# ViT layer with a top-2 expert stage: plain partial and final writes in place of scatter-adds, tiles of two halves

## The diff under test

The two records of a token go to lists of two kinds: that of its lower expert and that of its higher one. The first 36 tiles take the lists of lower experts, start from the residual, which ScalarE makes from the record (mean and 1 + deviation are stored in it), and write the row plainly to a DRAM buffer `partial`, at the place of the token's other record. The last 36 tiles take the lists of higher experts, load those partial rows, and write the finished rows to `out`. Each tile consists of two halves of 256 records with an expert each, so ScalarE copies two w1 a tile, first products take 256 rows a time and GELU 256 columns. VectorE weighs and adds in one instruction. The stage before stores no residual, and the tables of experts and places have an entry for each half.

```diff
-        def weigh(i, j):                                  # ScalarE
-            act.wait_ge(share_here, own(i, j))
-            wait(act, added[j], OPENED + ADDS * i if lives(i, j, -STEPS) else 0)
-            for c in range(TILES):
...
-                ins = act.activation(y_sb[:, j, c, :], y_full[:, c, :], ACT.Copy, scale=share[:, j, c:c + 1])
+        def residual(i, j):                               # ScalarE, first 36 tiles
+            act.wait_ge(x_loaded[j], 32 * (i + 1))
+            wait(act, y_done, own(i, j, -STEPS))
+            for c in range(TILES):
+                ins = act.activation(begun_with[:, j, c, :], x_in[:, j, c, 0:D], ACT.Identity,
+                                     bias=x_in[:, j, c, AT_MEAN:AT_MEAN + 1], scale=x_in[:, j, c, AT_KEEP:AT_KEEP + 1])
+            ins.then_inc(residual_done, 1)
...
-            act.activation(w1_sb[:, j % 2, :], every[:, bass.ds(e, 1), 0:SIDE]...)
+            for h in range(2):
+                e = expert(act, i, j, h)
+                act.activation(w1_sb[:, j % 2, h, :], every[:, 0, bass.ds(e, 1), :]...)
...
-            for f in range(KC):
-                act.activation(hidden(j)[:, f, :], hidden(j)[:, f, :], ACT.Gelu, ...)
+            for h in range(2):
+                e = expert(act, i, j, h)
+                for f in range(KC):
+                    rows = hidden(j)[:, f, h * HALF:h * HALF + HALF]
+                    act.activation(rows, rows, ACT.Gelu, ...)
...
+        def weigh(i, j, second):                          # VectorE
+            if is_second(i, j, second):
+                dve.wait_ge(partial_loaded[j], 32 * (i + 1 - TURNS // 2))
+            else:
+                dve.wait_ge(residual_done, own(i, j))
...
+                ins = dve.scalar_tensor_tensor(y_sb[:, j, c, :], y_full[:, c, :], share[:, j, c:c + 1],
+                                               begun_with[:, j, c, :], ALU.mult, ALU.add)
...
-                        mm = pe.matmul(hidden(j)[:, f, :], w[:, h, k, f * P:(f + 1) * P], x[:, o, k, :], ...)
+                for half in range(2):
+                    rows = slice(half * HALF, half * HALF + HALF)
...
+                            mm = pe.matmul(hidden(j)[:, f, rows], w[:, h, k, f * P:(f + 1) * P], x[:, o, k, rows], ...)
...
-                    out, bass.IndirectOffsetOnAxis(ap=row_of[:, j, c:c + 1], axis=0),
-                    y_sb[:, j, c, :], None, compute_op=ALU.add).then_inc(added[j], 16)
+                    dst, bass.IndirectOffsetOnAxis(ap=row_of[:, j, c:c + 1], axis=0),     # partial, then out
+                    y_sb[:, j, c, :], None).then_inc(written[j], 16)
...
+    def load_partial(sp, i, j):                           # last 36 tiles, two turns ahead
+        wait(sp, y_done, own(i, j, -STEPS))
+        due = nc.values_load(due_of[0:1, bass.ds(STEPS * i + j - NA, 1)], ...)
+        sp.wait_ge(first_landed, due)
+        for h in range(2):
+            first = record(sp, i, j, h, START_A)
+            sp.dma_start(begun_with[:, j, halves(h), :], partial[bass.ds(first, HALF)]...)
...
-            def residual(i, j):                           # ScalarE, first stage
-                    ins = act.activation(r_sb[:, j, c, :], h1[:, c, 0:D], ACT.Identity, bias=shift[:, c:c + 1],
-                                         scale=keep[:, c:c + 1])
-            def store_r(i, j):                            # SyncE, first stage: r_sb to out
+            def keep_residual(tiles, turn_no, j):         # VectorE, first stage
+                dve.reciprocal(deviation[:, T], rstd[1][:, T]).then_inc(kept, 1)
+                dve.tensor_copy(rec[:, j, T, AT_MEAN:AT_MEAN + 1], moments[1][:, T, 0:1])
+                dve.wait_ge(kept, 2 * turn_no + 1)
+                dve.tensor_scalar(rec[:, j, T, AT_KEEP:AT_KEEP + 1], deviation[:, T].unsqueeze(2), 1.0, None, ALU.add)
```

More of the change, by code:

```diff
@@ L54 @@
 REC = D + 16
[L55 to L58, removed]
-STEPS = 4
-NX = -(-NX // STEPS) * STEPS
-MIN_X = -(-2 * TOKENS // W)
-MOST = -(-TOKENS // W)
+AT_SHARE, AT_ROW, AT_PARTNER, AT_KEEP, AT_MEAN = D, D + 2, D + 3, D + 4, D + 5
+HALF = W // 2
+HC = HALF // P
+REGION = TOKENS + HALF
+MOST = -(-TOKENS // HALF)
+STEPS = 4
+KIND = (TOKENS + (E - 1) * (HALF - 1)) // HALF
+KIND = -(-KIND // (2 * STEPS)) * 2 * STEPS
+NA = KIND // 2
+SPARE = KIND - -(-TOKENS // HALF)
+LISTS = E - 1
+assert SPARE == LISTS
+START_A = LISTS * REGION + SPARE * HALF
+NX = 2 * NA
+TURNS = NX // STEPS
 SCATTERS = 16 * 2 * TILES
-ADDS = 16 * TILES
-OPENED = 16
+WRITES = 16 * TILES
 FIRST = 2 * STEPS
 FIRST_FROM = 28
-assert (FIRST_FROM - 1) * W * 2 >= FIRST * W + E * (W - 1)
-PADS = 16 * (NX - MIN_X + 2 + -(-(NX - MIN_X) // 2) + E)
+assert (FIRST_FROM - 1) * W >= 2 * FIRST * HALF + E * (HALF - 1)
 Tokens = namedtuple("Tokens", "sync tensor scalar vector gpsimd")
-Experts = namedtuple("Experts", Tokens._fields + ("high_weights", "low_weights", "load", "load_b2", "transposes", "high_x",
-                                                  "low_x", "open_adds"))
+Experts = namedtuple("Experts", Tokens._fields + ("high_weights", "low_weights", "load", "load_b2", "transposes",
+                                                  "high_x", "low_x"))
 def vit_kernel(nc, x_fm, pos_fm, dense_w, dense_b, bias_cols, cls_rows, wq, wk, wv, router_fm, w1, b1_fm, w2, b2,
-               rope, mask, ident, iota, before, rows, cls_row, pad_row, starts, steps, numbers, adds_before, odd_rows, out):
-    assert NX - MOST > 0
-    records = nc.dram_tensor("records", [E * REGION + NX * W, REC], F32, kind="Internal").ap()
+               rope, mask, ident, iota, before, rows, cls_row, starts, steps, numbers, pads, out):
+    records = nc.dram_tensor("records", [2 * START_A, REC], F32, kind="Internal").ap()
+    partial = nc.dram_tensor("partial", [START_A + (LISTS + SPARE) * HALF, D], F32, kind="Internal").ap()
     top = ExitStack()
@@ L107, in vit_kernel @@
         cls_scattered, pads_stored = sem("cls_scattered"), sem("pads_stored")
-        arrivals = [(s, SCATTERS * B) for s in scattered] + [(cls_scattered, 32), (pads_stored, PADS)]
-        r_stored, cls_stored = [sem(f"r_stored{j}") for j in range(NJ)], sem("cls_stored")
-        first_in_out = [(s, 16 * B) for s in r_stored] + [(cls_stored, 16), (pads_stored, 16 * (NX - MIN_X + 2))]
+        arrivals = [(s, SCATTERS * B) for s in scattered] + [(cls_scattered, 32)]
         raw_loaded, table_ready = sem("raw_loaded"), sem("table_ready")
         o_mm, placed = sem("o_mm"), sem("placed")
[L114 to L119, removed]
+        tokens = phase1(nc, sem, wait, pair, raw, expert_of, record_of, due_of, b1_sb, ident_sb, scattered, cls_scattered,
+                        pads_stored, raw_loaded, table_ready, o_mm, placed, records, partial, x_fm, pos_fm, dense_w, dense_b,
+                        bias_cols, cls_rows, wq, wk, wv, router_fm, w1, w2, b1_fm, rope, mask, ident, iota, before, rows,
+                        cls_row, starts, steps, numbers, pads)
+        experts = phase2(nc, top, sem, wait, pair, raw, expert_of, record_of, due_of, share, row_of, b1_sb, ident_sb,
+                         arrivals, pads_stored, table_ready, o_mm, placed, records, partial, b2, out)
         block = top.enter_context(nc.Block())
@@ L146, in _, with phase1 @@
             experts.gpsimd(pool)
[L149 to L152, removed]
+def phase1(nc, sem, wait, pair, raw, expert_of, record_of, due_of, b1_sb, ident_sb, scattered, cls_scattered, pads_stored,
+           raw_loaded, table_ready, o_mm, placed, records, partial, x_fm, pos_fm, dense_w, dense_b, bias_cols, cls_rows, wq,
+           wk, wv, router_fm, w1, w2, b1_fm, rope, mask, ident, iota, before, rows, cls_row, starts, steps, numbers, pads):
     ctx = ExitStack()
@@ L188, in phase1 @@
         by_sin = sb("by_sin", [P, 2, 2, W])
+        sb("experts_end", [P, 1920])
         iota_sb = sb("iota_sb", [P, E])
@@ L245, in phase1 @@
         place_of = sb("place_of", [P, NJ, 2, TILES], U32)
[L247 to L250, removed]
+        count = sb("count", [P, 2 * E])
+        base = sb("base", [P, 2 * E])
+        fuller = sb("fuller", [P, 2 * E, MOST])
+        halves_of = sb("halves_of", [P, 2 * E])
+        halves_to = sb("halves_to", [P, 2 * E])
         ones = sb("ones", [P, E])
-        past, past_blocks = (sb(name, [P, NX - FIRST, E]) for name in ("past", "past_blocks"))
-        short, early = (sb(name, [P, NB, E]) for name in ("short", "early"))
+        past, past_halves = (sb(name, [P, KIND, E]) for name in ("past", "past_halves"))
         used = sb("used", [P, E + 1])
@@ L256, in phase1 @@
         used_step = sb("used_step", [P, E])
[L257 to L277, removed]
+        first_f = sb("first_f", [P, 2 * FIRST])
+        first_at = sb("first_at", [P, 2 * FIRST])
+        expert_f = sb("expert_f", [P, KIND])
+        skipped = sb("skipped", [P, KIND])
+        real_expert = sb("real_expert", [P, KIND])
+        end_of = sb("end_of", [P, 2 * E], I32)
+        due_f = sb("due_f", [P, NA])
```

(200 more changed lines are left out.)

380 lines of the change are left out of this document (180 added, 200 removed).

## The program it belongs to

```python
h = patches(x + pos) @ dense_w + dense_b            # 16 images x 1024 tokens x 256
h = concat([cls_tok, h], axis=1)                    # 16 x 1025 = 16400 tokens
n = layernorm(h)
Q, K, V = rope(n @ W_Q), rope(n @ W_K), n @ W_V
h = h + ((Q @ K.T) * decay) @ V                     # causal decay 0.96875**(i-j), no softmax
t = layernorm(h)                                    # "tokens" of the expert layer
probs = softmax(t @ router_w.T)                     # 8 experts
rw, re = top_k(probs, 2); rw = rw / rw.sum()
moe = t + sum_e combine[:, e] * (gelu(t @ w1[e] + b1[e]) @ w2[e] + b2[e])
out = h + moe
```

## Where the time went without the edit

| | |
|---|---|
| median of 3 runs | 1445.42 us (1442.09 to 1445.49) |
| profiled execution | 1445.21 us, span 1443.4 us |
| PE, DVE, ACT, POOL busy | 1299.3, 1052.1, 729.9, 972.5 us |
| expert stage | about 850 us to the end |
| moved by DMA | 167.41 MB |

### Its profile

One profiled execution on the slowest core, in us unless ns is written; L12 is line 12 of the kernel. 1 busy time (PEld: TensorE's weight loads), 2 busy tenths in 40 slices (PEclk: granted clock), 3 DMA queues, 4 the chain that ended last, 5 costly groups with the idle time before them and its releaser, 6 DMA issues. The chain is left out here.

```text
span 1443.4 us, 28770 instructions
## 1 busy us (share of the span) xinstructions
PE 1299.3 (90%) x8082; PEld 1139.8 (79%) x8083; DVE 1052.1 (73%) x2994; ACT 729.9 (51%) x1401; POOL 972.5 (67%) x817
## 2 busy tenths in 40 slices
PE   6899999999999999999999967989989899989991
PEld 5688888888888888888888856878877788877781
DVE  3688989989898998989898997555555555555551
ACT  1233334242423324242433355878878787878771
POOL 1236656666665756666665664868888888888887
PEclk9899999999999999999999977999999999999995
DMA  4712313122231313122231246778888888888875
GB/s 168 273 45 72 111 62 118 60 97 83 75 104 64 116 60 111 69 86 94 74 107 64 97 166 219 142 128 147 147 147 145 140 145 146 148 147 148 145 106 64
DMA packets 99542, 167.41 MB, mean 116 GB/s; under 512 B 15488, under 2 KB 75696, under 8 KB 99120
## 3 DMA queue, kind: packets, MB, share of 16 engines
q0 software_dynamic: 53952, 73.47, 27.6%
q1 hardware_dynamic: 45552, 93.47, 21.0%
HBM read 67.13 MB, written 99.77 MB: 116 GB/s over the span
## 5 line engine op out<-in xcount | busy, mean ns | idle before, releaser
L1728 POOL DMA_INDIRECT out<-raw,row_of x288 | 447.5, 1554 | 111.2 <-issue 67.2
L1383 POOL DMA_INDIRECT records<-rec,place_of x256 | 270.0, 1055 | 114.9 <-issue 70.7
L1579 PE MATMUL pair<-every,g_hi 128*128 x1152 | 231.4, 293 | 52.9 <-DVE y_full L1685 51.8
L1579 PEld LDWEIGHTS pair<-every,g_hi 128*128 128x128 f32 x1152 | 188.4, 196 | 79.9 <-issue 79.6
L778 ACT ACTIVATE kt_sb<-pair,key_scale 128x256 f32<-128x256 f32 x128 | 50.2, 474 | 380.1 <-PE pair L557 380.1
L1560 PE MATMUL pair<-x_hi,w_sb 128*128 128x512 f32 x576 | 198.4, 405 | 5.6 <-issue 5.6
L1676 DVE TENSOR_TENSOR g_lo<-pair,g_hi 128x512 fp32r<-128x512 f32 x144 | 92.7, 686 | 129.5 <-ACT g_hi L1623 129.5
L1579 PE MATMUL pair<-every,g_lo 128*128 x576 | 166.0, 288 | 0.0
L1632 ACT ACTIVATE raw<-y_full,share 128x256 f32<-128x256 f32 x288 | 123.0, 497 | 58.4 <-DVE y_full L1685 58.0
L1685 DVE TENSOR_TENSOR y_full<-pair,b_sb 128x512 f32<-128x512 f32 x144 | 92.8, 686 | 59.9 <-issue 54.2
L590 PE MATMUL pair<-z_sb,q_sb 128*128 128x264 f32 x512 | 134.8, 386 | 0.0
(11 more groups left out here) (221 smaller groups left out, 3148.3 us busy)
## 6 DMA issues: line engine op xcount, KB each, us to landing
x_in<-records SPq DMA_DIRECT2D x72, 544.0 KB, 4.6
x_sb<-x_fm SPq DMA_DIRECT2D x32, 512.0 KB, 4.0
out<-r_sb SPq DMA_DIRECT2D x32, 512.0 KB, 3.5
records<-pad SPq DMA_DIRECT2D x15, 544.0 KB, 4.7
out<-raw,row_of POOLq DMA_INDIRECT x288
records<-rec,place_of POOLq DMA_INDIRECT x258, 2.5
raw<-w SPq DMA_DIRECT2D x16, 256.0 KB, 5.6
rope_sb<-rope SPq DMA_DIRECT2D x1, 2048.0 KB, 8.2
```

The costliest lines, as they stand in the source:

```text
L1383: pool.indirect_dma_start(records, bass.IndirectOffsetOnAxis(ap=place_of[:, j, n, c:c + 1], axis=0), rec[:, j, c, :], None).then_inc(scatt ...
L1579: mm = pe.matmul(dst, x[:, o, k, c * P:(c + 1) * P], w, start=(n == 0), stop=(n == 3 * KC - 1))
L1728: pool.indirect_dma_start(out, bass.IndirectOffsetOnAxis(ap=row_of[:, j, c:c + 1], axis=0), y_sb[:, j, c, :], None, compute_op=ALU.add).th ...
```

## Forecast, written ahead of the run

With GpSimd no longer pacing, ScalarE was to bound the first 36 tiles (+29 us), TensorE with VectorE the last 36 (-11); with -6 for the attention stage and start, +12 us gave 1457 us, range 1420 to 1490.

## On the chip

Change in run time: +2.2%.

The kernel after took 1475.94 us (median of 4 runs, 1470.28 to 1478.33) against 1443.76 us beside it: ratio 1.0218, 95% interval 1.0183 to 1.0254: slower, though the interval leaves open whether by more than 2%. A ratio compares fast executions alone: one that took over 1.5% longer than the fastest of its kernel is left out of it. The profiled run of after spans 1475.4 us, that of before 1443.4 us: 32.0 us more.

What follows compares the result with a forecast made beforehand.

Steps and rivals of the forecast that it cites:

- GpSimd drops out: Expert stage: plain writes cost GpSimd 1.06 us each, 5.5 us a tile with gaps instead of 7.41, so it stops pacing.
- the last 36 tiles near 7.1 us each, -11 us in all: Expert stage, no residual: ScalarE 5.7 us, TensorE with VectorE hold a tile near 7.1 us; 36 x -0.3 = -11 us.
- the first 36 tiles, +29 us: Expert stage: ScalarE paces, 7.8 us busy, about 8.2 us a tile with gaps and register loads; 36 x 0.8 = +29 us.
- residual: ScalarE, first 36 tiles: four activations a tile at 0.52 us each, +2.1 us a tile.
- GELU pieces: ScalarE, first 36 tiles: four of 256 columns at about 0.41 us instead of two of 512 at 1.21, +0.4 us.
- second copy: ScalarE, first 36 tiles: a second weight copy a tile, +1.06 us.
- the first stage and the start, -6 us: Attention stage, TensorE near full: loses ScalarE's residual, stores, some small vector work; fewer pads stored at the start; -6 us.

## Looking back

### Why the prediction was wrong

The forecast was +12 us (1457); it was +32 us (1475.9 against 1443.8). The range, 1420 to 1490, held it.

**The main cause.** The change freed GpSimd, which had paced the stage with four scatter-adds a tile (7.4 us), and closed a loop of latencies over three engines (TensorE, ScalarE, VectorE) that takes 15.8 us for two tiles. VectorE's four weighing instructions were put between the low half of g and the next b2 add, and the expert's number for each half is read into a register behind the waits that the loop passes. With the weighing alone moved up in VectorE's order, and no instruction added or dropped, the kernel took 1403.6 us, 72.4 us less than the change and 2.75% less than the kernel before. With only the two register reads (TensorE's and VectorE's) put ahead of their waits it took 1420.6 us; with only TensorE's, 1438.5 us.

**Right: GpSimd drops out.** A plain write was forecast at 1.06 us (four with their gaps are 5.6 us, not the 5.5 of the forecast) and holds GpSimd 0.96 us, and it then idles for VectorE.

**The step that failed: the last 36 tiles near 7.1 us each, -11 us in all.** I took the busy times of TensorE (6.7 us a tile) and ScalarE (5.7) and a small margin. No engine was full: a tile took 7.83 us with TensorE busy 87% of the time, and these tiles cost 14.8 us more than before. That is 26 us, more than the whole miss of 20 us; the end of the kernel went 8.8 us the other way. The new order in VectorE's queue and the place of the register reads were in the diff, and I priced neither. With the weighing moved, the same tiles take 6.85 us, near TensorE's own 6.6 us.

**Right in size by luck: the first 36 tiles, +29 us.** They cost 31.9 us more. I charged that to ScalarE at 8.2 us a tile. Its parts were right (residual 0.52 us an instruction, GELU pieces 0.40, second copy 1.0), but its instructions overlap: with the two register reads moved, ScalarE is busy all the time and does all of it in 7.24 us, less than the 7.48 us that these tiles took before. At that pace they would have cost about 9 us less, not 29 us more (an estimate, 36 x 0.24); measured with the reads moved, and the step at the tables still there, they cost 2.6 us more. With the residual left out altogether the kernel did not get faster but took 1512.6 us. What these tiles paid was the same loop, one step of 15.8 us while VectorE worked out tables, and a lower clock.

**Not foreseen: the clock.** In the kernel after, from 920 to 1040 us, the granted clock averages 0.90. In every other tile of that stretch TensorE stands for 2.2 us and more, then runs most of its second products with pairs of matmuls at 0.63 us where they take 0.40 us at 2.4 GHz, and the 4 us behind such a wait show a granted clock of 0.60, so for most of them the 1.2 GHz level (the row of these 4 us, the clock behind the five engines):

```profile
1013.50:1017.50 4.00, 3.99 (x21) 4.00 (x22) 3.19 (x9) 3.12 (x7) 1.80 (x2) 0.60 0.37 136
```

Tiles alternate 7.2 and 10.1 us there. Against the 7.9 us of the tiles behind it, the stretch costs about 10 us (an estimate, 16 tiles x 0.65). With TensorE's register read alone moved ahead of its waits, no wait of TensorE from 920 to 1130 us is over 1.7 us and the clock is 1.00, although TensorE still waits 6.4 us, just ahead of that window, while VectorE works out tables. With this table work moved from behind tile 2 to ahead of the stage TensorE waits 6.7 us there instead, and the alternation remained (1481.8 us). So such a stall alone is not enough, and the loop's waits keep the stretch up; what starts it is not shown. The page "TensorE: Matmul & The Clock Gate" of the Trainium skill, section "HAM oscillation — how this bites in real kernels", tells of a kernel whose waits, there for DMA, put TensorE back to the lower clock again and again; the trace agrees, with the 0.90 and the 0.60 above.

**Right in size: the first stage and the start, -6 us.** The first high copy of g came 5.8 us earlier; TensorE's first transposes of the stage were 3.4 us earlier. Which of the stores and small instructions left out gave this, no run took apart. **Left out: the end.** From the last tile's high copy of g to the end of the kernel it is 27.2 us instead of 36.0, 8.8 us less. GpSimd's shorter queue fits that: its scatter-adds ran back to back until 30.2 us behind that copy, its last plain write ends 20.3 us behind it. No run took it apart.

The page "Perfetto Trace Analysis" of the Trainium skill says in "Sequencer Loop" that an engine's sequencer puts engine instructions into a queue and executes control instructions in its own microcode. The trace agrees: VectorE's register reads stand as sequencer rows of 0.30 and 0.19 us in the chain, between the weighing and the b2 add.

### What to carry to other kernels

When a change relieves the engine that paces a pipelined loop, the next limit need not be an engine: go round the loop in each queue's order, add latencies and waits, and divide by the tiles it spans. A piece of work that nobody needs soon (here the weighing, whose result only goes out) belongs where its engine would stand idle anyway, as VectorE did for 0.9 to 1.5 us ahead of a low half of g, and not between two steps of the loop; a register read belongs ahead of the wait. The Trainium skill's "Perfetto Trace Analysis", in "Identifying the Most-Contended Engine", has the engine with the highest occupancy optimized first, and judges TensorE by its arithmetic and its weight loads. The weight loads were busy 84% of the time in the last 36 tiles, more than any other engine's work but TensorE's own 87%, but what helped was to shorten the waits: reordering without less work on any engine gave 72.4 us.

### What the hardware showed that I had not expected

Less work made the kernel slower: without ScalarE's residual the tiles alternate through the whole stage between 6.6 and 10.5 us, at a granted clock of 0.90, 1512.6 us against 1475.9. The same code of the last 36 tiles thus runs in two ways, 7.83 us a tile at full clock and about 8.6 us with TensorE stopping for about 2 us in every other tile; what sends a run one way or the other is not shown. A register read that stands behind a wait cost TensorE about 0.75 us here: it starts 1.0 us behind the b2 add with it, and 0.27 us behind it when the read is ahead.
